# A quarter of the Hadamard butterfly moved to GpSimd, and eleven weight loads moved into an earlier loop

## The chip, the cores and the metric

The kernel runs on all 8 cores of one Trainium2 chip. Each core owns 2048 of the 16384 rows of the sequence. The metric is the device time in microseconds of the slowest core; lower is better.

## What is computed

The reference is one layer of a gated scan followed by a Hadamard-rotated feed-forward, on x of 16384 x 2048 floats:

```python
x = x + attn(_layernorm(x))      # z = x @ W.T; h = z + sum_k eta[k]*m_k,  m_k[t] = lam[k]*m_k[t-1] + z[t]; layernorm of h
x = x + ffn(_layernorm(x))
# ffn:
x = fwht(x * SU_ug) / SCALE                       # Walsh-Hadamard over 2048
x = silu(x @ W_gate.T * s_g) * (x @ W_up.T * s_u) # 8192 wide
x = fwht(x * SU_dp) / SCALE                       # Walsh-Hadamard over 8192
x = x @ W_down.T * s_d
```

`fwht` over n = 2048 or 8192 is log2(n) rounds of (a+b, a-b) on pairs of blocks at distance 1, 2, 4, ...

## The kernel before, in words

The program is written as explicit instruction lists for five engines. `Q.emit` appends an instruction that raises the engine's own semaphore when it is done (`s_pe`, `s_dv`, `s_ac`, `s_sy`, `s_gp`), `Q.wait(other, n)` makes the next instructions of that engine wait for another's count, and a `SubQ` is a further semaphore for DMAs that an engine issues. So the order of the work on each engine is the order of the code, and a wait holds everything behind it on that engine. SY is the engine that the profile calls SP, GP the one that it calls POOL.

The stages follow one another on a core:

- **Prep** (`emit_prep_chunk`, from L396, called from the loop at L542). The scan's state at the core's first row is needed from all rows before it. 112 chunks of 128 rows of `xfull` are loaded by POOL (L403, a casting DMA from float32 to bf16) into the first three row-blocks of `wzT_s`, normalised by DVE and ACT into row-blocks 3 and 4 of the same tile, and multiplied on TensorE into `pp` (L470). `wzT_s` holds 16 row-blocks of 2048 columns; the loop uses 0 to 4 as scratch and leaves 5 to 15 alone. Load k waits until ACT and DVE are done with chunk k-3. After every seventh chunk `emit_a0_chunk` normalises one of the core's own 16 chunks and transposes it into `xlnT_s`.
- **Weights** (to L562). When PE, ACT and DVE are done with the loop, POOL issues 16 casting DMAs of 128 x 2048 that fill `wzT_s` with the weight W (L554, semaphore `GPZ`, which TensorE's first matmuls on it, L590 and L640, wait for), then 16 + 16 large ones that write bf16 copies of the up and gate weights to DRAM (L558, L561).
- **A1** (16 chunks). z = x W on TensorE (L640), the scan within the chunk as matmuls, a layernorm, the residual, and a store of the result (`x_dram<-hb`, L723). DVE's next write of `hb` waits for that store.
- **B0, B1.** Second layernorm, the 2048-wide transform, then the up and gate matmuls (L908, L915) whose product is stored to `v_dram`.
- **B2** (L961 to L1024), the 8192-wide transform. Eight column blocks `e` of 256 tokens are taken in turn. For each: SP issues 8 loads of `vq` (L974; two buffers, `p = e % 2`); 64 times TensorE multiplies 128 x 256 by the 128-point Hadamard matrix (L983) and ACT copies the result back into `vq` (L987); then DVE does six rounds of butterflies over the 64 blocks, at distances 1, 2, 4, 8, 16 and 32 blocks, in place; then SP issues 8 stores (L1022). Each round is three DVE instructions over 8192 elements in each of 128 partitions: `btmp = a + b` (L1003), `b = a - b` (L1005), `a = btmp` (L1007), each waiting for the one before it. In the SP list the stores of block e stand ahead of the loads of block e+1, and the stores wait for DVE's last copy.
- **B3.** The down matmul (L1137) over `v2sl` (SP loads) and `wdsl` (POOL loads, L1123), accumulated by DVE (L1145), then the last residual.

POOL issues only DMAs in this kernel, apart from four one-element memsets at the start; between the issue at L561 and the one at L1047 it has nothing to do.

Of the kernel before, what the change touches and what calls it, by code (L numbers as in the profile page):

```python
# [85 lines left out]
def build_nc():  # L86
# [7 lines left out]
    wzT = nc.dram_tensor("wzT", [D, D], F32, kind="ExternalInput")  # L94
# [29 lines left out]
    PE, DV, AC = Q("pe"), Q("dv"), Q("ac")  # L124
    SY, GP = Q("sy", dma=True), Q("gp", dma=True)
# [14 lines left out]
    GPZ = SubQ(GP)  # L140
# [8 lines left out]
    with contextlib.ExitStack() as top:  # L149
# [218 lines left out]
        wzT_s = stA.enter_context(nc.sbuf_tensor("wzT_s", [128, DC * D], BF16))  # L368
# [109 lines left out]
        def emit_a0_chunk(j):  # L478
            b = j % 2
            if j >= 2:  # L480
                SY.wait(AC, m_a0_ac[j - 2])
            m_ld = SYG[b].emit(lambda sy, j=j, b=b: sy.dma_start(
                out=G[b][:, :], in_=xown[j * 128:(j + 1) * 128, :]))
            DV.wait(SYG[b], m_ld)
            DV.emit(lambda dv, b=b: dv.reduce_sum(statc[:, 0:1], G[b][:, :], axis=AX.X))
            DV.wait(DV, DV.n)
            DV.emit(lambda dv: dv.tensor_scalar_mul(statc[:, 1:2], statc[:, 0:1], -1.0 / D))
            mdn = DV.n
            AC.wait(DV, mdn)
            msq = AC.emit(lambda ac, b=b: ac.activation(G2h[:, :], G[b][:, 0:1024], AF.Square))  # L490
            DV.wait(AC, msq)
            mr0 = DV.emit(lambda dv: dv.reduce_sum(statc[:, 2:3], G2h[:, :], axis=AX.X))
            AC.wait(DV, mr0)
            msq2 = AC.emit(lambda ac, b=b: ac.activation(G2h[:, :], G[b][:, 1024:2048], AF.Square))
            DV.wait(AC, msq2)
            DV.emit(lambda dv: dv.reduce_sum(statc[:, 6:7], G2h[:, :], axis=AX.X))
            DV.wait(DV, DV.n)
            DV.emit(lambda dv: dv.tensor_add(statc[:, 2:3], statc[:, 2:3], statc[:, 6:7]))
            DV.wait(DV, DV.n)
            DV.emit(lambda dv: dv.tensor_scalar_mul(statc[:, 3:4], statc[:, 2:3], 1.0 / D))  # L500
            DV.emit(lambda dv: dv.tensor_mul(statc[:, 5:6], statc[:, 1:2], statc[:, 1:2]))
            DV.wait(DV, DV.n)
            mvar = DV.emit(lambda dv: dv.tensor_sub(statc[:, 3:4], statc[:, 3:4], statc[:, 5:6]))
            AC.wait(DV, mvar)
            AC.emit(lambda ac: ac.activation(statc[:, 4:5], statc[:, 3:4], AF.Ln,
                                             bias=consts[:, 0:1]))
            AC.wait(AC, AC.n)
            mrs = AC.emit(lambda ac: ac.activation(statc[:, 4:5], statc[:, 4:5], AF.Exp,
                                                   scale=consts[:, 2:3]))
            if ka0 < 2:  # L510
                m_a0_ac.append(AC.n)
                m_a0_pe.append(PE.n)
                m_a0_norm.append(DV.n)
                return
            DV.wait(AC, mrs)
            if j >= 2:
                DV.wait(PE, m_a0_pe[j - 2])
            else:
                DV.wait(PE, m_prep_end_pe)
            mnorm = DV.emit(lambda dv, b=b: dv.tensor_scalar(  # L520
                Hh[b][:, :], G[b][:, :], statc[:, 1:2], statc[:, 4:5], ALU.add, ALU.mult))
            if ka0 < 3:
                m_a0_ac.append(AC.n)
                m_a0_pe.append(PE.n)
                m_a0_norm.append(DV.n)
                return
            PE.wait(DV, mnorm)
            for c in range(DC):
                slot = c % 2
                PE.wait(AC, slot_user[slot])  # L530
                mt = PE.emit(lambda pe, b=b, c=c, slot=slot: pe.transpose(
                    ptA[slot][:, 0:128],
                    Hh[b][:, c * 128:(c + 1) * 128], i128b_s[:, :]))
                AC.wait(PE, mt)
                mcp = AC.emit(lambda ac, c=c, j=j, slot=slot: ac.copy(
                    xlnT_s[:, c * T + j * 128: c * T + (j + 1) * 128],
                    ptA[slot][:, 0:128]))
                slot_user[slot] = mcp
            m_a0_ac.append(AC.n)
            m_a0_pe.append(PE.n)  # L540

        for _k in range(PREV):  # L542
            emit_prep_chunk(_k)
            if _k % 7 == 6:
                emit_a0_chunk(_k // 7)
        m_prep_end_dv = DV.n
        m_prep_end_ac = AC.n
        m_prep_end_pe = PE.n
# [1 line left out]
        GP.wait(PE, m_prep_end_pe)  # L550
        GP.wait(AC, m_prep_end_ac)
        GP.wait(DV, m_prep_end_dv)
        for c in range(DC):
            GPZ.emit(lambda gp, c=c: gp.dma_start(  # L554
                out=wzT_s[:, c * D:(c + 1) * D], in_=wzT[c * 128:(c + 1) * 128, :]))
        m_gp_wz = GPZ.n
        for c in range(DC):
            GPW.emit(lambda gp, c=c: gp.dma_start(  # L558
                out=wup_bf[c * 128:(c + 1) * 128, :], in_=wupT[c * 128:(c + 1) * 128, :]))
        for c in range(DC):  # L560
            GPW.emit(lambda gp, c=c: gp.dma_start(  # L561
                out=wgate_bf[c * 128:(c + 1) * 128, :], in_=wgateT[c * 128:(c + 1) * 128, :]))  # L562
# [398 lines left out]
        for e in range(8):  # L961
            p = e % 2
            if e == 0:
                SY.wait(SYV[0], SYV[0].n)
                SY.wait(SYV[1], SYV[1].n)
            if e >= 2:
                SY.wait(SYV2[p], m_v2st[e - 2])
            for cg in range(8):
                def ldq(sy, e=e, cg=cg, p=p):
                    src_ap = v_dram[cg * 1024:(cg + 1) * 1024, e * 256:(e + 1) * 256]  # L970
                    src_ap = src_ap.rearrange("(c q) t -> q c t", q=128)
                    dst_ap = vq2[p][:, cg * 8 * 256:(cg + 1) * 8 * 256].rearrange(
                        "q (c t) -> q c t", t=256)
                    return sy.dma_start(out=dst_ap, in_=src_ap)  # L974
                SYVQ[p].emit(ldq)
            mldq = SYVQ[p].n
            for c in range(JC):
                par = c % 2
                PE.wait(SYVQ[p], mldq)
                PE.wait(AC, prev_evq[par])  # L980
                if e >= 2:
                    PE.wait(DV, m_bf_end[e - 2])
                mmq = PE.emit(lambda pe, c=c, par=par, p=p: pe.matmul(  # L983
                    pq[par][:, 0:256], h128_s[:, :], vq2[p][:, c * 256:(c + 1) * 256],
                    start=True, stop=True))
                AC.wait(PE, mmq)
                mevq = AC.emit(lambda ac, c=c, par=par, p=p: ac.copy(  # L987
                    vq2[p][:, c * 256:(c + 1) * 256], pq[par][:, 0:256]))
                prev_evq[par] = mevq
            m_h128q = AC.n  # L990
            DV.wait(AC, m_h128q)
            prev = DV.n
            for dist in (1, 2, 4, 8, 16, 32):
                blkw = dist * 256
                ngrp = JC // (2 * dist)

                def bfq(dv, dist=dist, blkw=blkw, ngrp=ngrp, p=p, which=0):
# [12 lines left out]
                DV.wait(DV, DV.n)  # L1010
                DV.emit(lambda dv, f=bfq: f(dv, which=1))
                DV.wait(DV, DV.n)
                prev = DV.emit(lambda dv, f=bfq: f(dv, which=2))
            m_bf_end[e] = prev
            SY.wait(DV, prev)
            for cg in range(8):
                def stq(sy, e=e, cg=cg, p=p):
                    dst_ap = v2_dram[cg * 1024:(cg + 1) * 1024, e * 256:(e + 1) * 256]
                    dst_ap = dst_ap.rearrange("(c q) t -> q c t", q=128)
                    src_ap = vq2[p][:, cg * 8 * 256:(cg + 1) * 8 * 256].rearrange(  # L1020
                        "q (c t) -> q c t", t=256)
                    return sy.dma_start(out=dst_ap, in_=src_ap)  # L1022
                SYV2[p].emit(stq)
            m_v2st[e] = SYV2[p].n  # L1024
# [216 lines left out]
```

How the kernel before makes its waits and increments, by code:

```python
        def op(eng, f=f, inc=inc):  # L39
            ins = f(eng)
            ins.then_inc(self.sem, inc)
# [7 lines left out]
    def wait(self, other, val):  # L49
        if val > 0:
            self.ops.append(lambda eng, o=other, v=val: eng.wait_ge(o.sem, v))
# [27 lines left out]
        def op(eng, f=f):  # L79
            f(eng).then_inc(self.sem, 16)
```

## Time and profile before

| what | value |
|---|---|
| median of 3 runs | 6952.22 us (6853.46, 6952.22, 7026.98) |
| the profiled execution | 6874.74 us |
| its span on the slowest core (core 5) | 6873.1 us |
| spans of the eight cores | 6818.0 to 6873.1 us |
| mean granted TensorE clock | 0.795 to 0.798 of 2.4 GHz |
| busy: PE, DVE, ACT, POOL | 3490.2, 2380.3, 955.1, 220.8 us |

The span is the time from the first to the last instruction of the slowest core; 1.6 us lie around it. Stages overlap little, so that the span can be cut by stage: prep to 1038 us, the load of W to 1103, A1 to 2074, B0 to about 2480, B1 to 4285, B2 to 5415, B3 to the end. Line numbers are those of the kernel before unless the text says otherwise.

### The profile page before, as it was taken

Reading aid. Unit: us, or ns where it says so; the run is one execution under the profiler, and the core shown is the slowest. Engines: PE = TensorE matmul, PEld = TensorE weight load, DVE = VectorE, ACT = ScalarE, POOL = GpSimd, SP = SyncE. Lnnn points to the kernel's source line nnn. Section 1 sums busy time; section 2 is a strip of 40 time slices with the busy share of each in tenths; the row PEclk is TensorE's granted clock in tenths of the full one; section 3 lists DMA queues with packets and bytes.
Section 4 is the critical chain, followed back from the end, with each engine's and each line's share of the span. In section 5 each row is a group of like instructions: output and inputs, shape, how many; then the busy total and the mean of one; then the engine's idle time right before and its main releaser. Section 6 shows DMA issues by size and latency. Waiting matters only on the chain.

```text
span 6873.1 us, 50228 instructions; the slowest of 8 cores (6818.0 to 6873.1 us)
## 1 busy us (share of the span) xinstructions
PE 3490.2 (51%) x16543; PEld 1516.2 (22%) x16543; DVE 2380.3 (35%) x2879; ACT 955.1 (14%) x2027; POOL 220.8 (3%) x423
## 2 busy tenths in 40 slices
PE   0111113322561169999999999211112395664844
PEld 0000001000120024444444444000000142232311
DVE  5655551111345621111111111345433533232322
ACT  3444440000112230000000000211112000000000
POOL 0000001000000000000000000000000010010100
PEclk9999997555675569999999999555555697887977
DMA  3444439999211112222222221211231474555543
GB/s 74 78 79 80 77 60 137 124 123 124 65 55 55 43 39 60 60 57 58 57 56 56 56 60 49 67 49 49 67 80 49 116 184 103 161 124 140 145 143 85
DMA packets 413911, 574.26 MB, mean 84 GB/s; under 512 B 34201, under 2 KB 329693, under 8 KB 403421
## 3 DMA queue, kind: packets, MB, share of 16 engines
q1 hardware_dynamic: 355710, 403.25, 20.2%
q0 software_dynamic: 57952, 167.81, 18.5%
q8 instruction: 142, 2.33, 0.1%
q14 instruction: 107, 0.88, 0.1%
HBM read 638.05 MB, written 167.77 MB: 117 GB/s over the span
## 4 chain that ended last, share of the span: by engine, by line
PE 45%; DVE 23%; DMA 13%; issue 7%; ACT 6%; SPq 4%; another core or an unknown queue 1%; DVEq 1%; ACTq 0%; POOL 0%; POOLq 0%
PE pd L1137 13%; PE pu L908 13%; PE pg L915 13%; DMA x_dram<-hb 5%; DMA ep<-x_dram 4%; DVE statc L413 3%; DVE vq L1005 3%; DVE btmp L1003 3%; PE pz L640 2%; SPq L974 2%; DVE vq L1007 2%; ACT vq L987 1%; PE pq L983 1%; SPq L1022 1%
## 5 line engine op out<-in xcount | busy, mean ns | idle before, releaser
L1137 PE MATMUL pd<-wdsl,v2sl 128*128 128x512 bf16 x4096 | 901.2, 382 | 447.6 <-DMA v2sl<-v_dram 378.1
L908 PE MATMUL pu<-uT_s,wslab 128*128 128x512 bf16 x4096 | 906.2, 379 | 0.8 <-ACT uT_s L857 0.8
L915 PE MATMUL pg<-uT_s,gslab 128*128 128x512 bf16 x4096 | 904.9, 379 | 0.0
L930 DVE SCALAR_TENSOR_TENSOR vtmp<-pu,wsupT,silb 128x1024 f32<-128x1024 f32 x128 | 164.3, 1283 | 1550.1 <-ACT silb L924 1550.1
L983 PE MATMUL pq<-vq,h_s 128*128 128x256 bf16 x512 | 184.2, 372 | 859.1 <-DMA vq<-v_dram 774.5
L1137 PEld LDWEIGHTS pd<-wdsl,v2sl 128*128 128x128 bf16 x4096 | 401.2, 98 | 947.6 <-issue 478.7
L1145 DVE TENSOR_TENSOR acc<-acc,pd 128x512 f32<-128x512 f32 x512 | 351.9, 687 | 639.6 <-PE pd L1137 639.6
L640 PE MATMUL pz<-wzT_s,xlnT_s 128*128 128x512 bf16 x1024 | 302.5, 468 | 517.5 <-DVE carry_bf L692 516.4
L908 PEld LDWEIGHTS pu<-uT_s,wslab 128*128 128x128 bf16 x4096 | 401.0, 98 | 485.3 <-issue 3.1
L915 PEld LDWEIGHTS pg<-uT_s,gslab 128*128 128x128 bf16 x4096 | 400.8, 98 | 483.3
L470 PE MATMUL pp<-w4b,wzT_s 128*128 128x4 bf16 x1792 | 63.3, 166 | 680.1 <-DVE wzT_s L459 680.1
L1003 DVE TENSOR_TENSOR btmp<-vq 128x8192 bf16<-128x8192 bf16 x48 | 212.4, 4425 | 564.0 <-ACT vq L987 559.8
L924 ACT ACTIVATE silb<-pg,wsgT 128x1024 f32<-128x1024 f32 x128 | 142.7, 1115 | 1611.5 <-PE pg L915 1611.5
L987 ACT CAST vq<-pq 128x256 bf16<-128x256 f32 x512 | 184.6, 372 | 857.9 <-PE pq L983 857.7
L640 PEld LDWEIGHTS pz<-wzT_s,xlnT_s 128*128 128x128 bf16 x1024 | 115.9, 115 | 713.0 <-issue 643.5
L983 PEld LDWEIGHTS pq<-vq,h_s 128*128 128x128 bf16 x512 | 53.5, 104 | 989.9 <-issue 989.8
L413 DVE TENSOR_REDUCE statc<-wzT_s 128x1 f32<-128x2048 bf16 x112 | 255.1, 2278 | 0.1
L672 DVE COPY hb<-ph 128x1024 f32<-128x1024 f32 x32 | 39.2, 1224 | 584.9 <-DMA x_dram<-hb 365.0
L834 PE MATMUL ptB<-i128b_s,HB 128*128 128x128 bf16 x256 | 54.6, 265 | 320.5 <-DVE HB L818 282.0
L422 ACT ACTIVATE zbf<-wzT_s 128x2048 bf16<-128x2048 bf16 x112 | 213.9, 1910 | 18.0 <-DVE w4f L451 2.6
L1005 DVE TENSOR_TENSOR vq<-vq 128x8192 bf16<-128x8192 bf16 x48 | 212.4, 4425 | 5.0
L470 PEld LDWEIGHTS pp<-w4b,wzT_s 128*128 128x128 bf16 x1792 | 57.1, 104 | 688.1 <-issue 688.1
(145 smaller groups left out, 2143.9 us busy)
## 6 DMA issues: line engine op xcount, KB each, us to landing
v2sl<-v_dram SPq DMA_DIRECT2D x256, 512.0 KB, 12.9
wzT_s<-xfull POOLq DMA_DIRECT2D x112, 512.0 KB, 5.1
G<-xown SPq DMA_DIRECT2D x32, 1024.0 KB, 8.6
wup_bf<-wupT POOLq DMA_DIRECT2D x16, 2048.0 KB, 212.1
wgate_bf<-wgateT POOLq DMA_DIRECT2D x16, 2048.0 KB, 536.1
wslab<-wup_bf SPq DMA_DIRECT2D x512, 64.0 KB, 2.6
gslab<-wgate_bf SPq DMA_DIRECT2D x512, 64.0 KB, 2.4
v_dram<-vchB SPq DMA_DIRECT2D x64, 512.0 KB, 3.0
```

The costliest lines, as they stand in the source:

```text
L413: DV.emit(lambda dv, b3=b3, sp=sp: dv.reduce_sum(statc[:, sp:sp + 1], wzT_s[:, b3 * D:(b3 + 1) * D], axis=AX.X))
L422: mss = AC.emit(lambda ac, b3=b3, sp=sp: ac.activation(zbf[:, :], wzT_s[:, b3 * D:(b3 + 1) * D], AF.Square, accum_out=statc[:, sp + 2:sp + ...
L640: last = pe.matmul(pz2[par][:, s * 512:(s + 1) * 512], xlnT_s[:, c * T + j * 128: c * T + (j + 1) * 128], wzT_s[:, c * D + hh * 1024 + s * ...
L908: last = pe.matmul(pu[par][:, s * 512:(s + 1) * 512], wslab[w % 2][:, c * 256 + jj * 128: c * 256 + (jj + 1) * 128], uT_s[:, c * T + hh * ...
L915: last = pe.matmul(pg[par][:, s * 512:(s + 1) * 512], gslab[w % 2][:, c * 256 + jj * 128: c * 256 + (jj + 1) * 128], uT_s[:, c * T + hh * ...
L930: m_stt_prev = DV.emit(lambda dv, jc=jc, par=par: dv.scalar_tensor_tensor(vtmp2[:, :], pu[par][:, :], wsupT[:, jc:jc + 1], silb2[:, :], AL ...
L983: mmq = PE.emit(lambda pe, c=c, par=par, p=p: pe.matmul(pq[par][:, 0:256], h128_s[:, :], vq2[p][:, c * 256:(c + 1) * 256], start=True, sto ...
L987: mevq = AC.emit(lambda ac, c=c, par=par, p=p: ac.copy(vq2[p][:, c * 256:(c + 1) * 256], pq[par][:, 0:256]))
L1003: return dv.tensor_add(t, a, bb)
L1005: return dv.tensor_sub(bb, a, bb)
L1137: last = pe.matmul(pd[par][:, :], v2sl[sp_][:, jj * T + tch * 128: jj * T + (tch + 1) * 128], wdsl[sp_][:, jj * 512:(jj + 1) * 512], start ...
L1145: madd = DV.emit(lambda dv, tch=tch, par=par, ap=ap: dv.tensor_add(accs[ap][:, tch * 512:(tch + 1) * 512], accs[ap][:, tch * 512:(tch + 1) ...
```

## The change

Two edits. The first moves the loads of row-blocks 5 to 15 of `wzT_s` (W) into the prep loop, one after every tenth chunk; five are left behind the loop. The second splits each butterfly instruction of B2 by columns: DVE does the first three quarters of every block, POOL the last quarter, with the same three instructions; at the start of every round each engine waits for the other's last copy of the round before.

```diff
@@ the prep loop, and the loads behind it
             emit_prep_chunk(_k)
             if _k % 7 == 6:
                 emit_a0_chunk(_k // 7)
+            if _k % 10 == 9 and (5 + _k // 10) <= 15:
+                _c = 5 + _k // 10
+                GPZ.emit(lambda gp, c=_c: gp.dma_start(
+                    out=wzT_s[:, c * D:(c + 1) * D], in_=wzT[c * 128:(c + 1) * 128, :]))
...
-        for c in range(DC):
+        for c in range(5):
             GPZ.emit(lambda gp, c=c: gp.dma_start(
                 out=wzT_s[:, c * D:(c + 1) * D], in_=wzT[c * 128:(c + 1) * 128, :]))
@@ B2, the butterflies of block e
             DV.wait(AC, m_h128q)
-            prev = DV.n
+            GP.wait(AC, m_h128q)
+            prev_dv = DV.n
+            prev_gp = GP.n
             for dist in (1, 2, 4, 8, 16, 32):
                 blkw = dist * 256
                 ngrp = JC // (2 * dist)
-
-                def bfq(dv, dist=dist, blkw=blkw, ngrp=ngrp, p=p, which=0):
+                q2s = (blkw * 3) // 4
+
+                def bfq(eng, dist=dist, blkw=blkw, ngrp=ngrp, p=p, q2s=q2s,
+                        which=0, lohi=0):
...
-                    a = vv[:, :, 0, :]
-                    bb = vv[:, :, 1, :]
...
+                    if lohi == 0:
+                        a = vv[:, :, 0, 0:q2s]; bb = vv[:, :, 1, 0:q2s]; tt = t[:, :, 0:q2s]
+                    else:
+                        a = vv[:, :, 0, q2s:blkw]; bb = vv[:, :, 1, q2s:blkw]; tt = t[:, :, q2s:blkw]
...
-                DV.wait(DV, prev)
-                DV.emit(lambda dv, f=bfq: f(dv, which=0))
+                DV.wait(DV, prev_dv)
+                DV.wait(GP, prev_gp)
+                GP.wait(DV, prev_dv)
+                GP.wait(GP, prev_gp)
+                DV.emit(lambda dv, f=bfq: f(dv, which=0, lohi=0))
+                GP.emit(lambda gp, f=bfq: f(gp, which=0, lohi=1), inc=1)
                 DV.wait(DV, DV.n)
-                DV.emit(lambda dv, f=bfq: f(dv, which=1))
+                GP.wait(GP, GP.n)
+                DV.emit(lambda dv, f=bfq: f(dv, which=1, lohi=0))
+                GP.emit(lambda gp, f=bfq: f(gp, which=1, lohi=1), inc=1)
                 DV.wait(DV, DV.n)
-                prev = DV.emit(lambda dv, f=bfq: f(dv, which=2))
+                GP.wait(GP, GP.n)
+                prev_dv = DV.emit(lambda dv, f=bfq: f(dv, which=2, lohi=0))
+                prev_gp = GP.emit(lambda gp, f=bfq: f(gp, which=2, lohi=1), inc=1)
+            DV.wait(GP, prev_gp)
+            prev = DV.n
             m_bf_end[e] = prev
             SY.wait(DV, prev)
+            SY.wait(GP, prev_gp)
```

How the instructions stand, engine by engine. First POOL before, from the start of the prep loads (`xfull`) to the first instruction of B3; the letters behind "waits" are the semaphores of the engines, and L554 is a load of W:

```order
L403 DMA wzT_s<-xfull 128x2048 x3
L403 DMA wzT_s<-xfull 128x2048 [waits s_ac,s_dv] x109
L554 DMA wzT_s<-wzT 128x2048 [waits s_pe,s_ac,s_dv]
L554 DMA wzT_s<-wzT 128x2048 x15
L558 DMA wup_bf<-wupT 64x16384 x16
L561 DMA wgate_bf<-wgateT 64x16384 x16
```

The end of the same stretch of POOL after the change, from the last load of W inside the loop (L548) on, with the first round and the start of the second of block 0's butterflies (`vq`, `btmp`) behind it:

```order
L548 DMA wzT_s<-wzT 128x2048
L403 DMA wzT_s<-xfull 128x2048 [waits s_ac,s_dv] x2
L558 DMA wzT_s<-wzT 128x2048 [waits s_pe,s_ac,s_dv]
L558 DMA wzT_s<-wzT 128x2048 x4
L562 DMA wup_bf<-wupT 64x16384 x16
L565 DMA wgate_bf<-wgateT 64x16384 x16
L1013 TENSOR_TENSOR btmp<-vq 128x32x64 [waits s_ac,s_dv]
L1015 TENSOR_TENSOR vq<-vq 128x32x64 [waits s_gp]
L1017 COPY vq<-btmp 128x32x64 [waits s_gp]
L1013 TENSOR_TENSOR btmp<-vq 128x16x128 [waits s_dv,s_gp]
```

Eleven loads of W have gone from behind the loop into it, and between the weight DMAs and B3 POOL now has 144 compute instructions (8 blocks, 6 rounds, 3 each), of which the three of a round wait for each other and the first also for DVE.

DVE at the same place, the first round of block 0 and the start of the second, before:

```order
L1003 TENSOR_TENSOR btmp<-vq 128x8192 [waits s_ac,s_dv]
L1005 TENSOR_TENSOR vq<-vq 128x32x256 [waits s_dv]
L1007 COPY vq<-btmp 128x32x256 [waits s_dv]
L1003 TENSOR_TENSOR btmp<-vq 128x8192 [waits s_dv]
L1005 TENSOR_TENSOR vq<-vq 128x16x512 [waits s_dv]
```

and after:

```order
L1013 TENSOR_TENSOR btmp<-vq 128x32x192 [waits s_ac,s_dv]
L1015 TENSOR_TENSOR vq<-vq 128x32x192 [waits s_dv]
L1017 COPY vq<-btmp 128x32x192 [waits s_dv]
L1013 TENSOR_TENSOR btmp<-vq 128x16x384 [waits s_dv,s_gp]
L1015 TENSOR_TENSOR vq<-vq 128x16x384 [waits s_dv]
```

The same instructions stand in the same order, each three quarters as wide, and the first of every round but a block's first has one more wait, on POOL.

## Rows read from the trace of the kernel before

**Rows 1.** The page: busy time of each engine.

```profile
PE 3490.2 (51%) x16543; PEld 1516.2 (22%) x16543; DVE 2380.3 (35%) x2879; ACT 955.1 (14%) x2027; POOL 220.8 (3%) x423
```

**Rows 2.** Stretches: busy us (instructions) of each engine, clock, DMA share, GB/s.

```profile
40.00:1038.00 998.00, 123.19 (x2056) 84.57 (x2056) 596.01 (x1206) 417.23 (x895) 65.14 (x124) 1.00 0.40 74
1038.00:1103.00 65.00, 17.16 (x65) 5.74 (x64) 3.32 (x5) 0.00 (x0) 16.72 (x34) 1.00 1.04 151
1103.00:1719.00 616.00, 181.99 (x600) 61.31 (x600) 120.20 (x106) 33.32 (x43) 0.00 (x0) 0.60 1.00 125
4285.00:5415.00 1130.00, 184.16 (x512) 53.50 (x512) 535.07 (x145) 184.56 (x512) 3.85 (x8) 0.50 0.23 61
```

**Rows 3.** The chain that ended last, within B2 (4285 to 5415 us), by line.

```profile
by line: DVE vq L1005 18.8%; DVE btmp L1003 18.8%; SPq L974 11.3%; DVE vq L1007 9.8%; ACT vq L987 8.9%; PE pq L983 8.8%; issue 7.9%; SPq L1022 7.6%; DMA vq<-v_dram 6.2%; DMA v_dram<-vq 0.6%; ACTq L51 0.4%; POOL wdsl L1123 0.3%; DVEq L51 0.3
```

**Rows 4.** Timeline of DVE, block 0, first and last rounds: start us, us, instruction [idle before].

```profile
4341.63 4.42 DVE L1003 TENSOR_TENSOR btmp<-vq 128x8192 bf16<-128x8192 bf16 x1 [56.47 <-ACT vq L987]
...
4353.08 4.42 DVE L1003 TENSOR_TENSOR btmp<-vq 128x8192 bf16<-128x8192 bf16 x1
...
4407.96 2.29 DVE L1007 COPY vq<-btmp 128x8192 bf16<-128x8192 bf16 x1
```

**Rows 5.** Timeline of SP's DMA queue from block 0 to block 1.

```profile
4410.32 11.31 SPq L1022 DMA_DIRECT2D v_dram<-vq  x8
4421.68 19.92 SPq L974 DMA_DIRECT2D vq<-v_dram  x8
```

**Rows 6.** DVE's groups by form: names, shapes, count | busy us, mean ns | idle before.

```profile
L1005 DVE TENSOR_TENSOR vq<-vq 128x8192 bf16<-128x8192 bf16 x48 | 212.4, 4425 | 5.0
L1007 DVE COPY vq<-btmp 128x8192 bf16<-128x8192 bf16 x48 | 110.1, 2294 | 5.0
L814 DVE TENSOR_TENSOR btmp<-HB 128x1024 bf16<-128x1024 bf16 x64 | 44.3, 691 | 8.1 <-DVE HB L798 3.1
L818 DVE COPY HB<-btmp 128x1024 bf16<-128x1024 bf16 x64 | 27.3, 427 | 6.6
L715 DVE TENSOR_TENSOR hb<-hb,gam_b 128x2048 f32<-128x2048 f32 x16 | 36.7, 2292 | 1.7
L413 DVE TENSOR_REDUCE statc<-wzT_s 128x1 f32<-128x2048 bf16 x112 | 255.1, 2278 | 0.1
```

**Rows 7.** POOL's two largest groups, in the columns of rows 6.

```profile
L1123 POOL DMA_DIRECT2D wdsl<-wdnT x256 | 135.5, 569 | 1172.4 <-PE pd L1137 1166.7 <-issue 5.5
L403 POOL DMA_DIRECT2D wzT_s<-xfull x112 | 59.2, 529 | 930.9 <-ACT zbf L422 783.1 <-DVE wzT_s L459 147.8
```

**Rows 8.** Timeline behind the prep loop, and landing times of L554's DMAs.

```profile
1027.74 0.53 POOL L554 DMA_DIRECT2D wzT_s<-wzT  x1 [34.99 <-PE pstat L575]
...
1038.11 0.69 DVE L579 CAST bet_b<-pstat 128x512 bf16<-128x512 f32 x1 [0.83 <-PE pstat L575]
...
1082.35 6.32 PE L590 MATMUL pstat<-wzT_s,pprev_bf 128*4 128x512 bf16 x16 [44.34 <-DMA wzT_s<-wzT]
DMA to landing us min/median/max: 5.2/24.1/44.0
```

**Rows 9.** POOL in the prep loop: two loads in a row, and L403's landing times.

```profile
979.62 0.53 POOL L403 DMA_DIRECT2D wzT_s<-xfull  x1 [5.64 <-ACT zbf L422]
985.79 0.53 POOL L403 DMA_DIRECT2D wzT_s<-xfull  x1 [5.64 <-ACT zbf L422]
DMA to landing us min/median/max: 4.9/5.1/13.4
```

**Rows 10.** SP's queue in A1: stores of successive chunks, two early and two late.

```profile
1154.71 0.33 SPq L723 DMA_DIRECT2D x_dram<-hb  x1
...
1247.82 0.33 SPq L723 DMA_DIRECT2D x_dram<-hb  x1
...
1848.21 0.33 SPq L723 DMA_DIRECT2D x_dram<-hb  x1
...
1885.66 0.33 SPq L723 DMA_DIRECT2D x_dram<-hb  x1
```

More of the change, by code:

```diff
@@ L995, in build_nc @@
                 ngrp = JC // (2 * dist)
-                def bfq(dv, dist=dist, blkw=blkw, ngrp=ngrp, p=p, which=0):
+                q2s = (blkw * 3) // 4
+                def bfq(eng, dist=dist, blkw=blkw, ngrp=ngrp, p=p, q2s=q2s,
+                        which=0, lohi=0):
                     vv = vq2[p][:, :].rearrange("q (g two q2) -> q g two q2", two=2, q2=blkw)
-                    a = vv[:, :, 0, :]
-                    bb = vv[:, :, 1, :]
                     t = btmp2[:, 0:ngrp * blkw].rearrange("q (g q2) -> q g q2", q2=blkw)
+                    if lohi == 0:
+                        a = vv[:, :, 0, 0:q2s]; bb = vv[:, :, 1, 0:q2s]; tt = t[:, :, 0:q2s]
+                    else:
+                        a = vv[:, :, 0, q2s:blkw]; bb = vv[:, :, 1, q2s:blkw]; tt = t[:, :, q2s:blkw]
                     if which == 0:
-                        return dv.tensor_add(t, a, bb)
+                        return eng.tensor_add(tt, a, bb)
                     elif which == 1:
-                        return dv.tensor_sub(bb, a, bb)
+                        return eng.tensor_sub(bb, a, bb)
                     else:
-                        return dv.tensor_copy(a, t)
-                DV.wait(DV, prev)
-                DV.emit(lambda dv, f=bfq: f(dv, which=0))
+                        return eng.tensor_copy(a, tt)
+                DV.wait(DV, prev_dv)
[4 more added lines that the diff above has]
+                GP.emit(lambda gp, f=bfq: f(gp, which=0, lohi=1), inc=1)
                 DV.wait(DV, DV.n)
-                DV.emit(lambda dv, f=bfq: f(dv, which=1))
+                GP.wait(GP, GP.n)
+                DV.emit(lambda dv, f=bfq: f(dv, which=1, lohi=0))
+                GP.emit(lambda gp, f=bfq: f(gp, which=1, lohi=1), inc=1)
                 DV.wait(DV, DV.n)
-                prev = DV.emit(lambda dv, f=bfq: f(dv, which=2))
+                GP.wait(GP, GP.n)
[3 more added lines that the diff above has]
+            prev = DV.n
             m_bf_end[e] = prev
             SY.wait(DV, prev)
+            SY.wait(GP, prev_gp)
             for cg in range(8):
```

## The prediction

> **What bounds the kernel now.** I read the busy times of the page first: no engine is busy for more than 51% of the span, DVE for 35%, POOL for 3%, 195 of its 221 us in two groups of DMA issues [rows 1, 7]. Such averages decide nothing, so I cut the span by stage, and looked in each of the two stages that the change touches for the wait that ends last.
>
> In B2 (4285 to 5415 us) DVE is busy for 535 of 1130 us, and PE and ACT for 184 each, one after the other [rows 2]. The chain that ended last says that these parts add up: DVE's three lines have 18.8 + 18.8 + 9.8 = 47.4% of it, the DMA issues and landings, PE and ACT the rest [rows 3]. The two timelines show why. DVE's last copy of block 0 ends at 4410.25, SP issues the stores at 4410.32, and the loads of block 1 only at 4421.68, behind them [rows 4, 5]. Nothing of block 1 can begin before block 0's butterflies are over. So every microsecond of a round of butterflies, longer or shorter, shows in the time: there are 8 x 6 = 48 rounds and none has cover.
>
> Around the end of the prep loop, TensorE waits 44.34 us for the loads of W, to 1082.35 [rows 8]. After that, A1 runs under a saturated DMA system: share 1.00 from 1103 to 1719 [rows 2], where stores of successive chunks are 93.1 us apart (1154.71 to 1247.82), against 37.45 once the large weight copies are through (1848.21 to 1885.66) [rows 10].
>
> **Part 1, the loads of W.** Of 16 loads, 11 go into the prep loop. The first load is issued at 1027.74 and its kind takes at least 5.2 us to land, so it is in at about 1032.9; the last is in when PE starts, 1082.3 [rows 8]. That is (1082.3 - 1032.9) / 15 = 3.29 us a load. With five left, the fifth lands at 1032.9 + 4 x 3.29 = 1046.1. PE is ready at 1038.8, when the last of DVE's casts is done [rows 8], so the wait that was 44.3 us becomes some 7 us, and the saving is 36 us. It could not exceed 43.5 even if the last five came at once, since PE is then late itself. A1 is held by DMA bandwidth, so a start that is 36 us earlier would be worth nothing if the weight copies ended when they did. But their queue also moves up by the 11 loads taken out of it: both ends of A1's slow phase shift alike. Bounds: 0 to 43; I take 36.
>
> What the 11 loads cost in the loop: a POOL issue of 0.53 us each, where POOL sits idle 5.6 us between loads [rows 9], and 3.3 us of DMA each, where DMA's share is 0.40 [rows 2]. The next x load stands behind the load of W in POOL's list, and is issued one chunk, 6.17 us, later; an x load is issued almost three chunks before its use and lands in 5.1 us [rows 9]. DVE's reduce, which reads it, waited 0.1 us in all 112 chunks [rows 6]. Even 3.3 us more on a landing is covered by two chunks, 12.3 us. Cost 0; without that cover at most 11 x 3.3 = 36, which would cancel the gain.
>
> **Part 2, the butterflies.** A round lasts 4353.08 - 4341.63 = 11.45 us [rows 4]: 4.425 + 4.425 + 2.294 = 11.14 busy [rows 6], and 0.31 in three gaps.
>
> DVE's three quarters: the add takes 4425 ns for 8192 elements and 691 for 1024, which is 0.521 ns an element; the copy 2294 and 427, 0.260 an element [rows 6]. For 6144: 691 + 5120 x 0.521 = 3358 ns and 427 + 5120 x 0.260 = 1760. A round on DVE is then 3.36 + 3.36 + 1.76 = 8.48, with gaps 8.79 us. If POOL were hidden entirely, a round would save 2.66 us, and 48 rounds 128 us. That is all that this part can gain.
>
> POOL's quarter, 2048 elements: no row has POOL computing, so I bound it by DVE's rows. At best it runs at DVE's double rate: 691 + 1024 x 0.521 = 1.22 us an add, 0.69 a copy, 3.1 us a round. A middle value is one pass per operand at the rate of a single element at a time, 2278 ns for 2048 elements of bf16 (the reduce) [rows 6]: 4.56 an add, 2.28 a copy, 11.4 a round. Worst is a further pass for writing: 6.83 and 4.56, 18.2 a round. I take the middle. Even DVE needs 2.29 us for a two-operand instruction over 2048 elements where it has no double rate (L715) [rows 6], so the lowest price would mean that POOL has the double rate too; for POOL to fit within DVE's 8.8 us, an add would have to stay under 3.4.
>
> The Trainium skill (GPSIMD Engine Reference, section "3.1 Elementwise — side-by-side cycle accounting") gives 4497 ns for such an add of 2048 float32 elements on that engine; by it a round would be some 0.1 us shorter than by my middle value, and the total 6 us less. No run here shows it yet.
>
> Do the two engines run side by side or one after the other? They work at the same moment on interleaved pieces of the same tiles. The trace has POOL beside a busy DVE only with DMA issues, at 529 ns each [rows 7], which says nothing of two engines that both stream operands. Side by side, a round lasts as long as its longer half: max(8.8, 11.4 + 0.4) = 11.8 us, the 0.4 being the gaps and one more crossing between engines. One after the other, it is 8.48 + 11.39 + 0.4 = 20.3 us. I take the second. DVE's rate of 0.521 ns an element with two operands is one that it reaches only by fetching two streams at once, and a second reader of the same memory that costs it nothing would be a gift; between the ends +0.3 and +8.8 us a round, this is the choice that decides the sign.
>
> The Trainium skill (SBUF — State Buffer, section "Who interferes with whom") says that a VectorE instruction with two SBUF inputs and a GpSimd instruction that reads SBUF exclude each other for a whole instruction, and that VectorE's fast copies do so too. By it the sum is the one with 20.3 us; nothing in the trace before can confirm or deny it.
>
> The added wait at each round's start, on POOL, is in DVE's list; behind it stand all later rounds, and behind those SP's stores and the next block's loads. So POOL's last copy holds everything.
>
> **The sum.** 48 rounds x (20.28 - 11.45) = +424. Loads of W: -36. Together +388. On the profiled execution, 6874.7, that is 7262 us. The median of the runs shown is 77 above that execution and the lowest run 21 below it; I put the forecast half way between execution and median, 7300 us.
>
> **The rivals**, all on 6874.7, with -36 for W:
>
> - *Side by side, POOL at the middle price.* POOL is the longer half: 48 x (11.8 - 11.45) = +17. Time 6856, no difference. For it: separate engines, separate instruction streams. Against it: nothing but the streams they share.
> - *Side by side, POOL slow.* 18.2 + 0.4 = 18.6 us a round, +344; 7183.
> - *One after the other, POOL fast.* 8.48 + 3.14 + 0.4 = 12.0, +27; 6866.
> - *Faster: side by side, and POOL fast.* The place is POOL's add L1013 of the changed kernel. If two adds and a copy of 2048 elements fit into 8.8 us (an add under 3.4), DVE sets the round, -128; with W 6711, 2.4% less. It decides from that 3.4 us; from 4.4 on (2.5 x 4.4 + 0.4 = 11.4) nothing of it is left. Against it is that a fresh engine would need more than the undoubled rate of DVE's own reduce for each operand.
> - *W buys nothing*: if A1's slow phase still ends at the same moment, everything above is 36 higher. It changes no sign.
>
> **How the numbers follow.** One after the other at middle to slow price 0.72; side by side slow 0.10; side by side middle 0.08; one after the other fast 0.03; side by side fast 0.07. The likeliest case alone, with adds from 3.5 to 6 us and copies at half that, spans 7136 to 7435 before the runs' own spread. The range is 7030 to 7560: below it lie the three cases around 6711 to 6866 (0.18), above it the dearest price of one after the other. A measurement of this kernel can tell about 2% from no change. Faster by over 2% is the last case alone, close to the line: 0.06. Within 2%: 0.12. Slower by over 2%: 0.82.
>
> **What would show it.** In the changed profile: PE's wait for W at L594 falls from 44 to about 7 us, and the stores of A1 keep their distances of 93 and 37 us but begin 36 us earlier. DVE's adds of 6144 elements last 3.36 us if undisturbed; if the engines exclude each other, they (or POOL's) appear stretched or idle gaps of the other's length stand between them, and a round is about 20 us. B2 grows from 1130 to about 1550 us. I am wrong if rounds last under 12 us, which would mean that the engines overlap; wrong in size if POOL's adds are far from 4.6 us; and wrong on part 1 if the prep loop, 998 us here, has grown by tens.

## The result

The changed kernel takes 7317.83 us (median of 9 runs) against 6970.86 us for the kernel before (10 runs); the ratio is 1.0445, 95% interval [1.0374, 1.0516], so it is slower. In some executions the cores of one half of the chip are granted a lower clock and the slowest core comes in several per cent later; the ratios leave those out, the medians do not. The profiled execution of the changed kernel took 7167.25 us, with spans of 7091.4 to 7165.7 us on the eight cores, against 6818.0 to 6873.1 before.

Where the 292.6 us between the two spans lie, by the timelines below: DVE's first butterfly begins at 4301.79 us instead of 4341.63 (-39.8); from there to the end of the last copy, on whichever engine it is, 1361.1 us pass instead of 1052.3 (+308.8); and what follows takes 1502.8 instead of 1479.1 (+23.7). These two are the slowest cores of their executions, core 4 after and core 5 before. On core 0 of both the same three differences are -43.6, +309.8 and -6.8 us, so only the middle one is the same on both. The median span of cores 0 to 3 went from 6836.4 to 7102.4 us, +266.

The page, busy time of each engine; it answers to [rows 1]:

```profile
PE 3495.1 (49%) x16543; PEld 1516.9 (21%) x16543; DVE 2603.3 (36%) x2879; ACT 960.1 (13%) x2027; POOL 1056.9 (15%) x567
```

POOL has gained 836 us of busy time, and DVE, from which a quarter of the butterflies was taken, has 223 us more, not less. The chain that ended last in the butterfly stage (4301 to 5680 us), against [rows 3]:

```profile
by line: POOL btmp L1013 25.1%; POOL vq L1015 24.3%; POOL vq L1017 11.3%; PE pq L987 10.1%; SPq L978 8.7%; issue 6.9%; SPq L1043 6.2%; DMA vq<-v_dram 4.2%; ACT vq L991 2.3%; DMA v_dram<-vq 0.6%; POOLq L51 0.2%; ACTq L51 0.1%; SPq L51 0.0%
```

DVE's 47.4% have become 60.7% on POOL. By that view alone POOL is a slow engine that sets the round. The timelines say otherwise. DVE in the first two rounds, start us and duration us, against [rows 4]:

```profile
4301.79 3.36 DVE L1013 TENSOR_TENSOR btmp<-vq 128x6144 bf16<-128x6144 bf16 x1 [55.70 <-ACT vq L991]
4305.25 7.00 DVE L1015 TENSOR_TENSOR vq<-vq 128x6144 bf16<-128x6144 bf16 x1
4312.35 5.40 DVE L1017 COPY vq<-btmp 128x6144 bf16<-128x6144 bf16 x1
4319.60 3.36 DVE L1013 TENSOR_TENSOR btmp<-vq 128x6144 bf16<-128x6144 bf16 x1 [1.85 <-POOL vq L1017]
```

and POOL over the same time, and its last copy of the stage:

```profile
4301.82 7.20 POOL L1013 TENSOR_TENSOR btmp<-vq 128x2048 bf16<-128x2048 bf16 x1 [3255.62 <-ACT vq L991]
4309.17 6.96 POOL L1015 TENSOR_TENSOR vq<-vq 128x2048 bf16<-128x2048 bf16 x1
4316.28 3.21 POOL L1017 COPY vq<-btmp 128x2048 bf16<-128x2048 bf16 x1 [0.15 <-POOL vq L1015]
4319.64 7.22 POOL L1013 TENSOR_TENSOR btmp<-vq 128x2048 bf16<-128x2048 bf16 x1
...
5659.64 3.23 POOL L1017 COPY vq<-btmp 128x2048 bf16<-128x2048 bf16 x1
```

DVE's add, first in the round, takes its undisturbed 3.36 us. The subtraction has the same operands and the same width, and takes 7.00. It ends at 4312.25, which is POOL's add's end (4309.02) plus 3.23; and POOL's subtraction ends at 4316.13, 3.88 after that. If 3.36 us is what DVE's subtraction needs by itself, it finished about one such length after POOL's add did, and the rest of its 7.00 us is a wait that the profile counts as busy time. DVE's copy is stretched in the same way: it ends 1.62 us after POOL's subtraction. A round lasts 19.64 - 1.82 = 17.82 us, against 11.45.

What the loads of W did, as TensorE saw it (L594 is L590 of before), against [rows 8]:

```profile
1027.69 2.64 POOL L558 DMA_DIRECT2D wzT_s<-wzT  x5 [34.98 <-PE pstat L579]
1045.42 4.81 PE L594 MATMUL pstat<-wzT_s,pprev_bf 128*4 128x512 bf16 x14 [7.48 <-DMA wzT_s<-wzT]
```

The wait is 7.48 us instead of 44.34, and the stage behind starts 36.9 us earlier.

### The profile page after: what moved, and what is told of

The parts are those of the page before. It is cut to its first block, busy times and chain, and to the rows that moved or that the text cites. A ratio compares the mean times of both kernels' runs of the same rounds, so it can differ in the third digit from the quotient of the medians.

```text
span 7165.7 us, 50635 instructions; the slowest of 8 cores (7091.4 to 7165.7 us)
## 1 busy us (share of the span) xinstructions
PE 3495.1 (49%) x16543; PEld 1516.9 (21%) x16543; DVE 2603.3 (36%) x2879; ACT 960.1 (13%) x2027; POOL 1056.9 (15%) x567
## 4 chain that ended last, share of the span: by engine, by line
PE 43%; DVE 15%; DMA 12%; POOL 12%; issue 7%; ACT 5%; SPq 4%; another core or an unknown queue 1%; DVEq 1%; ACTq 0%; POOLq 0%
PE pd L1158 13%; PE pu L912 12%; PE pg L919 12%; DMA x_dram<-hb 5%; POOL btmp L1013 5%; POOL vq L1015 5%; DMA ep<-x_dram 4%; DVE statc L413 3%; POOL vq L1017 2%; PE pq L987 2%; PE pz L644 2%; SPq L978 2%; SPq L1043 1%; DMA vq<-v_dram 1%
## 5 line engine op out<-in xcount | busy, mean ns | idle before, releaser
L1158 PE MATMUL pd<-wdsl,v2sl 128*128 128x512 bf16 x4096 | 904.4, 383 | 469.6 <-DMA v2sl<-v_dram 396.7
L1013 POOL TENSOR_TENSOR btmp<-vq 128x2048 bf16<-128x2048 bf16 x48 | 346.2, 7213 | 3767.3 <-ACT vq L991 3761.2
L1013 DVE TENSOR_TENSOR btmp<-vq 128x6144 bf16<-128x6144 bf16 x48 | 161.2, 3358 | 647.4 <-ACT vq L991 573.4
L1015 DVE TENSOR_TENSOR vq<-vq 128x6144 bf16<-128x6144 bf16 x48 | 336.5, 7011 | 5.0
L1015 POOL TENSOR_TENSOR vq<-vq 128x2048 bf16<-128x2048 bf16 x48 | 334.7, 6973 | 6.9
L1144 POOL DMA_DIRECT2D wdsl<-wdnT x256 | 135.5, 568 | 1196.6 <-PE pd L1158 1190.6
L1017 DVE COPY vq<-btmp 128x6144 bf16<-128x6144 bf16 x48 | 259.9, 5415 | 4.9
L413 DVE TENSOR_REDUCE statc<-wzT_s 128x1 f32<-128x2048 bf16 x112 | 255.2, 2278 | 0.1
```

The source lines that it names most:

```text
L413: DV.emit(lambda dv, b3=b3, sp=sp: dv.reduce_sum(statc[:, sp:sp + 1], wzT_s[:, b3 * D:(b3 + 1) * D], axis=AX.X))
L1013: return eng.tensor_add(tt, a, bb)
L1015: return eng.tensor_sub(bb, a, bb)
L1017: return eng.tensor_copy(a, tt)
L1158: last = pe.matmul(pd[par][:, :], v2sl[sp_][:, jj * T + tch * 128: jj * T + (tch + 1) * 128], wdsl[sp_][:, jj * 512:(jj + 1) * 512], start ...
```

## The experiments

Three readings of those timelines are possible. **Exclusion**: one engine's instruction keeps the other's out for its whole length, and what looks stretched is waiting. **Slow POOL**: the engines run side by side, POOL's add costs 7.2 us by itself, and DVE's longer instructions have some other cause. **Sharing**: both engines go on at once, each slowed by the other, and the sum comes out alike. The last is answered by the trace of the changed kernel itself. POOL's add starts 0.03 us behind DVE's add and is under way for all of it, and yet DVE's add takes 3.36 us in each of the 48 rounds (3357 to 3359 ns), its length with POOL idle in the next experiment. If the two shared, it would be longer.

### In turns: POOL starts when DVE's three instructions are done

```diff
-                GP.wait(DV, prev_dv)
                 GP.wait(GP, prev_gp)
                 DV.emit(lambda dv, f=bfq: f(dv, which=0, lohi=0))
...
                 prev_dv = DV.emit(lambda dv, f=bfq: f(dv, which=2, lohi=0))
+                GP.wait(DV, prev_dv)
                 GP.emit(lambda gp, f=bfq: f(gp, which=0, lohi=1), inc=1)
...
```

> The changed kernel, but POOL's three instructions of a round begin only when DVE's three are done, so that the engines never work at once. My theory (each instruction excludes the other engine's for its whole length, and the length of the stretched ones is waiting): alone, POOL's add lasts 3.86 us instead of 7.2, its copy 1.7 instead of 3.2, DVE's subtraction 3.36 instead of 7.0 and its copy 1.76 instead of 5.4; the round lasts 17.9 to 18.6 us against 17.85, and the time is 0 to 35 us above the changed kernel's, ratio to the kernel before 1.040 to 1.050. Rival (POOL's add costs 7.2 us by itself, side by side with DVE): the round is 8.8 + 17.5 = 26.3 us, 405 us more than the changed kernel, ratio 1.10.

Ratio to before 1.0507 [1.0483, 1.0531], just above the 1.040 to 1.050 expected. The profiled execution took 7180.4 us, only 13 more than the changed kernel's, but that compares two slowest cores; the median span of cores 0 to 3 is 7165.8 us against 7102.4, 63 more, as 48 rounds of 1.4 us ask. POOL alone, one round, and DVE's start of the next:

```profile
4306.97 4.02 POOL L1013 TENSOR_TENSOR btmp<-vq 128x2048 bf16<-128x2048 bf16 x1 [3258.37 <-DVE vq L1017]
4311.14 4.03 POOL L1015 TENSOR_TENSOR vq<-vq 128x2048 bf16<-128x2048 bf16 x1
4315.32 1.89 POOL L1017 COPY vq<-btmp 128x2048 bf16<-128x2048 bf16 x1 [0.15 <-POOL vq L1015]
```
```profile
4298.14 3.36 DVE L1013 TENSOR_TENSOR btmp<-vq 128x6144 bf16<-128x6144 bf16 x1 [55.03 <-ACT vq L991]
4301.60 3.36 DVE L1015 TENSOR_TENSOR vq<-vq 128x6144 bf16<-128x6144 bf16 x1
4305.06 1.76 DVE L1017 COPY vq<-btmp 128x6144 bf16<-128x6144 bf16 x1
4317.31 3.36 DVE L1013 TENSOR_TENSOR btmp<-vq 128x6144 bf16<-128x6144 bf16 x1 [10.49 <-POOL vq L1017]
```

This run decides against slow POOL. Left to itself, POOL's add takes 4.02 us and not 7.2 (the starts of POOL's three instructions, 4.17 and 4.18 us apart, say the same), and DVE's subtraction and copy 3.36 and 1.76 and not 7.00 and 5.40. The round is 19.2 us, 1.4 longer than with the engines released together, and longer than I had expected (17.9 to 18.6). In turns the six lengths (8.48 + 9.94 = 18.42 us) and six gaps (0.75) add up. Released together, each instruction that waited ends 0.13 to 0.15 us sooner behind the other engine's end than its own length (five of them, 0.72 us), and only one gap of 0.11 is left. That is all that running "in parallel" bought. Slow POOL had forecast 26.3.

### Another share: an eighth and a half

The edit for an eighth; for a half the new line is `q2s = blkw // 2`.

```diff
-                q2s = (blkw * 3) // 4
+                q2s = (blkw * 7) // 8
```

> The changed kernel with an eighth of each block on POOL instead of a quarter. My theory (the pieces add up): DVE 3.89 + 3.89 + 2.03 = 9.8 us, POOL half of 9.4 = 4.7 and a little fixed cost, the round 14.6 to 15.0 us against 11.45 before and 17.85 with a quarter; with W's 37 us the time is +115 to +135 us, ratio 1.017 to 1.020. Rival (POOL's instructions are slow but run beside DVE's): POOL's 8.8 us are hidden behind DVE's 10.1, and the time is 100 us less than before, ratio 0.985.

> The changed kernel with half of each block on POOL. My theory (the pieces add up): DVE 2.29 + 2.29 + 1.23 = 5.8 us, POOL 7.6 + 7.6 + 3.3 = 18.5, the round 24.3 us, time +580 us on the kernel before. The rival (POOL's own costs are 7.2, 7.0 and 3.2 us for a quarter, side by side with DVE) gives a round of 34.8 us and +1080 us.

With an eighth the ratio is 1.0164 [1.0142, 1.0186]; with a half the one execution took 7445.49 us, where the fastest run of before on that chip was 6834.28. DVE's first round and the next start, an eighth and then a half:

```profile
4303.08 3.89 DVE L1013 TENSOR_TENSOR btmp<-vq 128x7168 bf16<-128x7168 bf16 x1 [55.89 <-ACT vq L991]
4307.08 5.61 DVE L1015 TENSOR_TENSOR vq<-vq 128x7168 bf16<-128x7168 bf16 x1
4312.78 3.74 DVE L1017 COPY vq<-btmp 128x7168 bf16<-128x7168 bf16 x1
4317.53 3.89 DVE L1013 TENSOR_TENSOR btmp<-vq 128x7168 bf16<-128x7168 bf16 x1 [1.00 <-POOL vq L1017]
```
```profile
4303.06 2.29 DVE L1013 TENSOR_TENSOR btmp<-vq 128x4096 bf16<-128x4096 bf16 x1 [55.87 <-ACT vq L991]
4305.45 9.81 DVE L1015 TENSOR_TENSOR vq<-vq 128x4096 bf16<-128x4096 bf16 x1
...
4327.66 2.29 DVE L1013 TENSOR_TENSOR btmp<-vq 128x4096 bf16<-128x4096 bf16 x1 [3.56 <-POOL vq L1017]
```

Rounds of 11.45, 14.45, 17.82 and 24.60 us for a share of nothing, 1/8, 1/4 and 1/2. From 1/8 on each further 1024 elements cost about 3.4 us (3.37, and 6.78 for two), and the first ones 3.0. Both rounds are near the forecasts of exclusion, 14.6 to 15.0 and 24.3 us, and far from those of slow POOL. None of the three shares gains, and by these slopes no other would: 1024 more elements cost POOL about 4.7 us a round, save DVE 1.3, and next to nothing overlaps. With the least POOL work DVE's subtraction is shortest though it is widest, which POOL's being slow beside it does not explain.

### What of POOL's work excludes DVE's

Both kernels have the loads of W as in the change, the butterflies on DVE alone and one POOL instruction on scratch tiles at the start of each round: a memset, or in the other kernel `gp.tensor_copy(jk[0][:, :], jk[1][:, :])`.

```diff
                 DV.wait(DV, prev)
+                GP.wait(DV, prev)
+                GP.wait(GP, GP.n)
+                GP.emit(lambda gp: gp.memset(jk[0][:, :], 0.0), inc=1)
                 DV.emit(lambda dv, f=bfq: f(dv, which=0))
```

> Loads of W as in the change, all butterflies on DVE as before, and POOL writes zeros into a scratch tile of 2048 bf16 elements at the start of each round, beside DVE's add (an instruction that reads nothing). If engines exclude each other only where POOL reads, DVE's add stays at 4.42 us and the round at 11.45. If any POOL instruction excludes DVE's, DVE's add or subtraction is longer by the length of the memset (I expect 1 to 2 us) and 48 rounds cost 50 to 100 us.

> As the kernel with the memset, but POOL copies one scratch tile of 2048 bf16 elements into another, so it reads and writes a memory that DVE never touches. My theory (exclusion by instruction, wherever the data lies): POOL's copy waits for DVE's add, then DVE's subtraction waits for the copy, 1.9 us alone; the subtraction lasts 6.2 instead of 4.42 us, the round 13.2 to 13.3 us, +87 us over the kernel with the loads of W alone. Rival (the conflict comes from working on the same tiles): round 11.45, nothing lost.

One execution each, 6819.42 and 6867.44 us; the fastest of before on that chip was 6853.12. The groups in the butterfly stage, with the memset:

```profile
L1010 DVE TENSOR_TENSOR vq<-vq 128x8192 bf16<-128x8192 bf16 x48 | 212.4, 4425 | 5.0
L1008 DVE TENSOR_TENSOR btmp<-vq 128x8192 bf16<-128x8192 bf16 x48 | 212.4, 4424 | 562.6 <-ACT vq L992 558.4
L1016 POOL MEMSET jk<- 128x2048 bf16 x48 | 86.6, 1804 | 4207.5 <-DVE vchB L938 3196.3 <-DVE vq L1012 1011.2
```

and, in time, with the copy, one round:

```profile
4302.36 4.42 DVE L1010 TENSOR_TENSOR btmp<-vq 128x8192 bf16<-128x8192 bf16 x1
4306.88 5.92 DVE L1012 TENSOR_TENSOR vq<-vq 128x8192 bf16<-128x8192 bf16 x1
4312.91 2.29 DVE L1014 COPY vq<-btmp 128x8192 bf16<-128x8192 bf16 x1
4315.31 4.42 DVE L1010 TENSOR_TENSOR btmp<-vq 128x8192 bf16<-128x8192 bf16 x1
```
```profile
4302.44 6.09 POOL L1018 COPY jk<-jk 128x2048 bf16<-128x2048 bf16 x1 [61.36 <-DVE vq L1014]
...
4367.21 1.90 POOL L1018 COPY jk<-jk 128x2048 bf16<-128x2048 bf16 x1 [6.86 <-DVE vq L1014]
```
```profile
4435.10 4.43 DVE L1010 TENSOR_TENSOR btmp<-vq 128x8192 bf16<-128x8192 bf16 x1 [68.08 <-ACT vq L994]
4439.63 4.43 DVE L1012 TENSOR_TENSOR vq<-vq 128x8192 bf16<-128x8192 bf16 x1
```

The memset, 1.80 us beside DVE's add, costs DVE nothing. The copy waits for the add to end (it spans 6.09 us, of which 1.89 are its own when nothing holds it) and DVE's subtraction then waits for the copy: 5.92 instead of 4.42, and a round of 12.95 us. That is a little less than the 6.2 and 13.2 to 13.3 expected. The last two fences are a control within the same run. At the start of a block POOL does not wait for ACT as DVE does, so its copy runs while DVE is idle: it takes 1.90 us, and DVE's subtraction in that round 4.43. So 40 of the 48 rounds are stretched. POOL's copy touches no byte that DVE uses. So it is not the shared tile, and not POOL's being active: a POOL instruction that reads SBUF (the chip's on-chip memory) and a DVE instruction with two SBUF operands take turns. That is what the Trainium skill states (SBUF — State Buffer, section "Who interferes with whom"): such instructions exclude each other for the whole instruction, and a GpSimd instruction that only writes does not. These runs agree with both halves of the rule. DVE's bf16 copy has one operand and was held all the same in the changed kernel, 5.40 instead of 1.76 us; a POOL memset beside that copy was not run.

### ACT in POOL's place

Here `which=2` is the copy of the first three quarters of each block and `which=3` that of the last.

```diff
                 DV.wait(DV, prev)
+                DV.wait(AC, prev_ac)
...
+                AC.wait(DV, DV.n)
                 prev = DV.emit(lambda dv, f=bfq: f(dv, which=2))
+                prev_ac = AC.emit(lambda ac, f=bfq: f(ac, which=3))
```

> Loads of W as in the change, adds and subtractions on DVE alone, and the copy of each round split by columns as in the change, the last quarter on ACT instead of POOL. My theory (the exclusion is between DVE and POOL only): DVE's copy of 6144 elements lasts 1.76 us undisturbed, ACT's of 2048 some 1.9 us beside it; the round 11.1 to 11.3 us, the time within 15 us of the kernel with the loads of W alone. If any second engine that reads and writes the tile stretches DVE's instruction, DVE's copy lasts 3.6 us or more, the round 13 us, +75 us.

```profile
L1016 ACT COPY vq<-btmp 128x2048 bf16<-128x2048 bf16 x48 | 91.2, 1901 | 440.7 <-DVE vq L1010 440.7
L1013 DVE COPY vq<-btmp 128x6144 bf16<-128x6144 bf16 x48 | 84.5, 1760 | 5.3 <-DVE vq L1010 0.5
```

Both copies run at their own pace at the same time. By DVE's timeline a round is 11.04 us (4315.12 to 4326.16) instead of 11.45; the profiled execution took 6778.39 us, the one of before on that chip 6821.92, of which the loads of W account for some 34 (measured below). With the copy split in the same proportion as in the change, neither half is held, and an engine that was idle does a quarter of it. The run shows this for ACT's copy beside DVE's copy; ACT reading SBUF beside DVE's adds was not run.

### The loads of W alone

> Only the first edit: eleven loads of W in the prep loop, butterflies as before. My theory: TensorE's wait for W falls from 44.3 us to about 7 us and every stage behind it begins about 37 us earlier, so the span of an undisturbed core is 37 us less than before, ratio 0.9945. Rival: the slow phase of A1 ends when the weight copies end, whatever the start, and the time is that of before, ratio 1.000.

The edit is the first half of the diff ahead. The ratio came out as 1.0181 [1.007, 1.0293], not the 0.9945 expected, and by itself it would say that the edit lost time. It goes by the slowest core. In the profiled execution that was core 7, 6895.1 us at a granted clock of 0.784, where cores 0 to 3 had 0.796 to 0.797. The median span of cores 0 to 3 was 6788.7 us, against 6820 to 6826 in the four executions of before that the ratio rests on. Core 0 in SP's queue: the first store of A1, the eighth, which is the last at the wide distance, the last, and the load behind it, which begins the next stage:

```profile
1123.25 0.33 SPq L727 DMA_DIRECT2D x_dram<-hb  x1
...
1737.04 0.33 SPq L727 DMA_DIRECT2D x_dram<-hb  x1
...
2023.67 0.33 SPq L727 DMA_DIRECT2D x_dram<-hb  x1
2024.05 0.29 SPq L757 DMA_DIRECT2D su_b<-suugin  x1
```

The eighth store and the same load of the kernel before, on its core 0:

```profile
1772.67 0.33 SPq L723 DMA_DIRECT2D x_dram<-hb  x1
...
2059.53 0.29 SPq L753 DMA_DIRECT2D su_b<-suugin  x1
```

The slow phase of A1 ends 35.6 us earlier and A1 itself 35.5, so the rival fails and the gain outlives the stage that is bound by DMA. TensorE's wait for W was 11.05 us on this core, more than the 7 expected. By the span the gain is some 34 us, half a per cent. That is what cores 0 to 3 show; the time of the slowest core does not show it.

### The order of SP's list

The prediction had said that nothing of a block can begin before the butterflies of the block before are over, since SP's list puts the next loads behind the stores. This takes that order away:

```diff
+        emit_ldq(0)
+        emit_ldq(1)
         for e in range(8):
...
             m_v2st[e] = SYV2[p].n
+            if e + 2 < 8:
+                emit_ldq(e + 2)
```

> Loads of W as in the change, butterflies all on DVE, and SP's list in B2 reordered: the loads of blocks 0 and 1 come first, and those of block e+2 behind the stores of block e, so that a block's loads, matmuls and ACT copies can run under the butterflies of the block before. My theory (B2's parts add up only because of SP's order): two blocks take 68.7 of butterflies + 78 us (stores 18, loads 28, PE and ACT 32), that is 73 us a block instead of 137 to 141; B2 650 us instead of 1130, the time 500 to 520 us less than before, ratio 0.920 to 0.935. If instead PE and ACT are slowed by DVE's work, or the DMAs are the bound, B2 stays above 900 us and the ratio above 0.96.

Ratio 0.9270 [0.9207, 0.9333]; this kernel and the next have the first edit, W, as well. SP's queue:

```profile
4257.54 31.34 SPq L980 DMA_DIRECT2D vq<-v_dram  x16
4379.32 11.33 SPq L1034 DMA_DIRECT2D v_dram<-vq  x8
4396.00 13.59 SPq L980 DMA_DIRECT2D vq<-v_dram  x8
4448.06 11.33 SPq L1034 DMA_DIRECT2D v_dram<-vq  x8
4464.64 13.72 SPq L980 DMA_DIRECT2D vq<-v_dram  x8
4521.72 11.31 SPq L1034 DMA_DIRECT2D v_dram<-vq  x8
```

Stores of successive blocks are 68.7 and 73.7 us apart in turn, 71 on the mean. In the kernel before the stores of block 0 are at 4410.32 [rows 5] and those of block 1, in the same view, at

```profile
4547.99 11.30 SPq L1022 DMA_DIRECT2D v_dram<-vq  x8
```

which is 137.7 us; the later blocks of before are 140 to 142 us apart. DVE's butterflies, 68.7 us a block, are now nearly back to back. PE and ACT work under them, and DVE's adds still take 4425 ns on the mean and ACT's copies 373.

With the loads ahead and the copy removed, the rounds write into the other of two full tiles:

```diff
-                    t = btmp2[:, 0:ngrp * blkw].rearrange("q (g q2) -> q g q2", q2=blkw)
+                    src, dst = (vq2[p], btmp2) if dist in (1, 4, 16) else (btmp2, vq2[p])
...
-                prev = DV.emit(lambda dv, f=bfq: f(dv, which=2))
+                prev = DV.emit(lambda dv, f=bfq: f(dv, which=1))
```

> As the kernel with the loads ahead, and each round writes both a+b and a-b into the other of two full tiles, so that the copy goes: two instructions of 4.425 us, the round 9.0 instead of 11.45 us. Where stores, loads, PE and ACT (78 us for two blocks) already set half of the period, 14.5 us of a block are worth 7: 66 us a block, B2 580 us, 70 us less than with the loads ahead alone; ratio to before 0.910 to 0.925.

Ratio 0.9128 [0.9103, 0.9152], fastest run 6246.06 us. It beats both kernels. On core 0 of the profiled execution the stores of blocks 0 and 6 are at 4349.59 and 4723.91 us, 62.4 us a block, less than the 66 expected.

And the changed kernel, split and all, in that order:

> The changed kernel, both edits, with the loads of a block ahead of the butterflies of the block before. My theory: the butterflies of a block still take 107 us, but half of that is hidden under the other block's 78 us of stores, loads, PE and ACT; two blocks take 107 + 78 us, 93 a block against 73 for the kernel with the loads ahead and all butterflies on DVE, so B2 is 150 to 170 us longer than there (not the 307 us that the split costs in the serial order), and the time 370 to 350 us below that of before, ratio 0.945 to 0.955.

One execution, 6615.92 us; the fastest of before on that chip was 6821.92, a ratio of about 0.97 and not the 0.945 to 0.955 expected. Its stores:

```profile
4403.96 11.33 SPq L1051 DMA_DIRECT2D v_dram<-vq  x8
4420.60 13.79 SPq L980 DMA_DIRECT2D vq<-v_dram  x8
4511.14 11.30 SPq L1051 DMA_DIRECT2D v_dram<-vq  x8
```

107.2 us a block, the butterflies' own length (6 x 17.85). My arithmetic was at fault: two blocks cannot take less than twice the engine that both need, max(107, (107 + 78) / 2), and I had taken the second term. So the split costs 36 us a block here (107.2 against 71), hardly less than the 38 us (6 x 6.37) of the serial order.

## Why the prediction was right, and where it was off

**What bounds B2.** Right. All parts of a block added up, and every microsecond of a round showed: 6.37 us more a round times 48 is 306, and the stage grew by 308.8 (309.8 on core 0), to some 1440 us and not to the 1550 forecast. The run with SP's order changed shows the other side of the same statement.

**Part 1, the loads of W.** Right in both steps. The wait was forecast at 7 us and measured at 7.48 on the slowest core, 10.38 on core 0; the gain at 36 and measured at 35.5 at the end of A1 with this edit alone, 37 to 40 in the full change between the slowest cores. The stores of A1 kept their distances: the first is at 1118.24 us instead of 1154.71, and the second 93.0 us behind it. The prep loop did not grow: DVE's reduce (L413) still waited 0.1 us in all.

**Part 2, DVE's three quarters.** Forecast 3.36, 3.36 and 1.76 us; measured in turns 3.36, 3.36 and 1.76.

**Part 2, POOL's price.** This is the term that was mis-sized. I had taken one pass for each operand at the rate of DVE's reduce, 4.56 us an add and 2.28 a copy. Alone they take 4.02 and 1.89, 9.94 us a round and not 11.39. The Trainium skill's figure that the prediction named (GPSIMD Engine Reference, section "3.1 Elementwise — side-by-side cycle accounting") is 4497 ns for float32; these adds are bf16, so the two do not contradict each other, and no run here has float32 on POOL.

**Part 2, side by side or one after the other.** Right, and now shown rather than chosen: by DVE's add, which POOL's does not slow, and the ends of the other instructions in the changed kernel, by POOL's and DVE's lengths in turns, by the rounds at three shares, and by the copy on a foreign tile. It is what decided the sign. Side by side at POOL's measured price a round would be 9.94 + 0.4 = 10.4 us, an estimate, and the split would have saved some 50 us.

**The sum.** With 17.82 instead of 20.28 us, 48 rounds cost 306 us instead of 424, 118 less. Of the 2.46 us a round, 1.45 are POOL's price, 0.72 the starts of the instructions that run while they wait, and 0.29 the gaps, taken as 0.4 and measured as 0.11. The last two are small terms that the prediction had wrong as well: it let nothing overlap. The forecast for the profiled execution was 7262 us, and it took 7167: 95 too high, the 118 offset mainly by 24 us in the last stage on the slowest core. On the median of cores 0 to 3 the kernel lost 266 us; 306 for the rounds less 36 to 40 for W is 266 to 270, so the two parts account for all of it. That the median, 7317.83, lies near the 7300 forecast is luck: it includes the executions that the ratio leaves out. The ratio, 1.0445, is what tests the sum, which had said 1.056 (7262 / 6874.7).

**The rivals.** Side by side in all forms is refuted by the in-turns run; fast POOL by its 4.02 us, above the 3.4 at which the faster case would have begun even without exclusion. W buying nothing is refuted by core 0's 35.5 us.

The remaining 23.7 us behind the butterflies on the slowest core were not tested. TensorE's waits for the loads `v2sl` are 396.7 us there against 378.1 on the slowest core of before, but they differ from core to core (in the changed kernel from 348.5 to 396.7), and on core 0 the last stage was 6.8 us shorter than before. So nothing here ties them to the change.

## What to carry to other kernels

Before moving a share of an elementwise step to a second engine, ask whether the two can work at the same time at all: DVE and POOL could not, with DVE's two-operand adds and its bf16 copy against POOL's adds and copies, so every element moved cost its full price on the slower engine; ACT's copy could run beside DVE's. A busy engine in a profile may be waiting inside its instruction: compare the same shape in another place (3.36 against 7.00 us) before calling an engine slow. And where a stage's parts add up, look for the order in a queue that makes them add up first; loads moved ahead in SP's list were worth some 7%, W's half per cent included, against half a per cent for the best part of this change.

## What the runs showed that I had not expected

POOL's add of 2048 bf16 elements takes 4.02 us and its copy 1.89, so the instruction with two operands takes twice as long as that with one; DVE's add of that width would take 1.22 by [rows 6]. POOL's memset of the same size takes 1.80 us, nearly as long as the copy, though it reads nothing. When both engines had an instruction ready they alternated strictly, one instruction each: in 48 rounds POOL's add took between 6.93 and 7.22 us and DVE's subtraction between 6.99 and 7.02.
